# Latent attention with a quantised gate: the first output-projection pieces inside the last head, later bulk loads, gate and projection in alternating quarters

## Chip, cores, metric

One Trainium2 chip; the kernel runs on all eight of its cores. A pair of cores shares one of the four sequences, and each core takes half of its query rows (1024 of 2048). Every core runs the same program on its own data, and there is no exchange between cores. The metric is the device time of the slowest core in microseconds (us); lower is better.

## What is computed

The reference normalises x, runs causal attention with low-rank queries and a shared latent for keys and values, projects the heads' outputs back to the model width, and multiplies the result by a gate: SiLU of a linear layer whose weights are 4-bit integers with one scale and zero per 128 inputs.

```python
xn = layernorm(x)                                   # (4, 2048, 4096)
c_q, c_kv = xn @ w_q_down, xn @ w_kv_down           # widths 1536 and 512
# 32 heads of width 128 (+64 rotary): softmax(q k^T / sqrt(192)), causal, times v
out = heads.transpose(0, 2, 1, 3).reshape(b, s, H * DV)
s = out @ w_out                                     # 4096 x 4096, the "projection"
w = qweight * scales + scaled_zeros                 # 4096 x 4096, int32 in memory
g = silu(xn @ w.T + bias)                           # the "gate"
x = x + s * g
```

## The kernel before

Four stages run one after the other: normalisation with the latent projections (to about 165 us), the query down-projection, the 32 heads of attention (to about 1300 us), and the last stage, projection and gate in 16 column groups `oc` of 256 output columns.

In the **attention stage** a head has eight query tiles of 128 rows, taken in the order `ORDER = (7, 0, 6, 1, 5, 2, 4, 3)`; tile i meets 256(i+1) keys. For each, TensorE writes the scores (`scores`, L719/L720), VectorE masks them and takes the maximum (`maxima`, L842/L845), ScalarE the exponentials into `P` (`exponentials`, L913), the SP queue turns `P` into `PT` with a DMA transpose (L1014), and TensorE multiplies `PT` with the values (`values`, L733) four tiles later (`LAG = 4`). VectorE divides four tiles' outputs by their sums into `o_row` (L859), and SP turns that into `oT` (`turn_outputs`, L989). A next head's key, query and value projections fill the gaps; head 31 has no next head. The last four `values` of head 31 stand behind its last scores, with the first quarter of projection 0 between them (L795).

In the **last stage** both products have 32 blocks of 128 inputs; they go in four quarters `kc` of eight blocks, and a quarter is 64 matmuls of 256 columns over the eight row tiles. Before the change one group does its four projection quarters (L1072, banks 0 to 3), then its four gate quarters (L1091, banks 4 to 7), then the next group follows. With b = 4 oc + kc counting quarters:

- Projection weights: GpSimd's queue loads quarter b, 1 MB of float32 cast to bfloat16, into `wo_r[b % 4]` (L1053) once the quarter of four before is used.
- Gate weights: 1 MB of integers into `q_st[b % 2]` (ScalarE's queue at L959 for b = 0 and 1, then SP at L995), dequantised by VectorE into `w_nat[b % 2]` (`dequantise`, L1152), turned by SP into `wg_r[b % 4]` by two DMA transposes (`turn_weights`, L1002).
- The gate's other operand is the normalised input in `xnT`, which attention's buffers displaced: 8 MB come back from `xn_scr` in four 2 MB quarters on ScalarE's queue (`load_quarter`, L918), each when the buffers under it are free.
- After projection oc ScalarE copies banks 0 to 3 into `s_keep` (L1125, semaphore `sp_cp`); after gate oc VectorE adds the bias (L1163), ScalarE takes SiLU (L1129), VectorE multiplies and adds x (L1172, L1176), and ScalarE's queue stores the rows (L1113) and loads later ones (L1108).

All engines run fixed lists in order. For the change three lists matter. **ScalarE** does the six small and large loads at L959 to L963 inside head 31, then after its last exponentials the four `load_quarter`, then the first four row loads `x_t` (L1108), then the copies of projection 0. **SP** does the turns of `P` in order of the exponentials, after them output half 62, weights quarter 0, output half 63, weights quarter 1. **TensorE** waits at quarter 3 of projection 0 for output half 63, since that quarter reads heads 24 to 31.

```python
            load_quarter(0)                    # ScalarE, behind its last exponentials
            ac.wait_ge(s_mm, 20 * H)
            load_quarter(1)
            ac.wait_ge(pv_mm, NSLOT)
            load_quarter(2)
            ac.wait_ge(o_ld[1], 16 * H)
            load_quarter(3)
```

Of the kernel before, what the change touches and what calls it, by code (L numbers as in the profile page):

```python
# [18 lines left out]
NT = 1024  # L19
# [115 lines left out]
def build_nc():  # L135
# [25 lines left out]
    with ExitStack() as top:  # L161
# [70 lines left out]
        wo_r = [at(f"wo_r{k}", [128, 2048], BF16, R2 + 4 * KB * k) for k in range(4)]  # L232
        q_st = [at(f"q_st{k}", [128, 2048], I32, R2 + 16 * KB + 8 * KB * k) for k in range(2)]
# [19 lines left out]
        def bank(k):  # L253
            return ps_all[:, 512 * k:512 * k + 512]

# [381 lines left out]
        def _(pe):  # L637
# [100 lines left out]

            pe.wait_ge(a_trcp, 16)
# [47 lines left out]
            pe.wait_ge(s_exp, NSLOT)  # L787
            pe.wait_ge(o_ld[0], 16 * 31)
            pe.wait_ge(o_ld[1], 16 * 31)
            pe.wait_ge(wo_ld[0], 16)  # L790
            for rt in range(8):
                if rt % 2 == 0:
                    values(NSLOT - LAG + rt // 2)
                for k in range(8):
                    mm = pe.matmul(bank(rt // 2)[:, (rt % 2) * 256:(rt % 2) * 256 + 256],  # L795
                                   oT[:, k * NT + rt * 128:k * NT + rt * 128 + 128],
                                   wo_r[0][:, k * 256:k * 256 + 256],
                                   start=(k == 0 and rt % 2 == 0), stop=False, skip_group_check=True)
            mm.then_inc(wo_used, 1)
# [78 lines left out]
        def _(ac):  # L878
# [42 lines left out]

            ac.wait_ge(xs_st, 16)
# [5 lines left out]
            for h in range(H):  # L928
                more = h + 1 < H
                for p in range(8):  # L930
# [25 lines left out]
                    if h == H - 1 and p == 1:  # L956

                        for b in range(2):
                            ac.dma_start(out=q_st[b][:].rearrange("p (t n) -> p t n", t=4),  # L959
                                         in_=q_t[0, b].rearrange("t k p n -> p (t k) n")  # L960
                                         ).then_inc(qs_ld[b], 16)
                            ac.dma_start(out=scz[b][:], in_=scz_t[b]).then_inc(sz_ld[b], 16)
                            ac.dma_start(out=bias_bc[b][:],  # L963
                                         in_=bias_t[b:b + 1, :].to_broadcast([128, 256])
                                         ).then_inc(b_ld[b], 16)

            load_quarter(0)
# [3 lines left out]
            load_quarter(2)  # L971
            ac.wait_ge(o_ld[1], 16 * H)
            load_quarter(3)

        @blk.sync
        def _(sp):
# [14 lines left out]

            def turn_weights(b):
                sp.wait_ge(w_deq, b + 1)
                if b + 2 < 64:
                    sp.dma_start(out=q_st[b % 2][:].rearrange("p (t n) -> p t n", t=4),  # L995
                                 in_=q_t[(b + 2) // 4, (b + 2) % 4].rearrange("t k p n -> p (t k) n")).then_inc(qs_ld[b % 2], 16)
# [27 lines left out]
            turn_outputs(2 * H - 1)  # L1024
            turn_weights(1)
# [18 lines left out]
        def _(gp):  # L1044
            gp.wait_ge(pj_mm, own_groups_done(31))
            for b in range(64):
                if b >= 4 and b % 4 < 3:
                    gp.wait_ge(wo_used, 3 * (b // 4 - 1) + b % 4 + 1)
                elif b >= 4:
                    gp.wait_ge(sp_mm, b - 3)  # L1050
                if b == 2:
                    gp.wait_ge(s_exp, NSLOT)
                gp.dma_start(out=wo_r[b % 4][:].rearrange("p (k n) -> p k n", k=4),  # L1053
                             in_=wout_t[b // 4, b % 4].rearrange("k p a n -> p k (a n)")).then_inc(wo_ld[b % 4], 16)

        @blk.tensor
        def _(pe):
            for oc in range(16):
                for kc in range(4):
                    b = 4 * oc + kc  # L1060
                    if b == 0:
                        continue
                    if b == 3:
                        pe.wait_ge(o_ld[0], 16 * H)
                        pe.wait_ge(o_ld[1], 16 * H)
                    pe.wait_ge(wo_ld[b % 4], 16 * (b // 4 + 1))
                    for rt in range(8):
                        if kc == 0 and rt % 2 == 0:
                            pe.wait_ge(sp_cp, 4 * (oc - 1) + rt // 2 + 1)
                        for k in range(8):  # L1070
                            K = 8 * kc + k
                            mm = pe.matmul(bank(rt // 2)[:, (rt % 2) * 256:(rt % 2) * 256 + 256],  # L1072
                                           oT[:, K * NT + rt * 128:K * NT + rt * 128 + 128],
                                           wo_r[b % 4][:, k * 256:k * 256 + 256],
                                           start=(K == 0 and rt % 2 == 0), stop=(K == 31),
                                           skip_group_check=True)
                        if kc == 3 and rt % 2 == 1:
                            mm.then_inc(sp_mm, 1)
                    if kc < 3:
                        mm.then_inc(wo_used, 1)  # L1080
# [149 lines left out]
```

## Time and profile before

| | us |
|---|---|
| median of 3 runs (2226.51 to 2231.51) | 2229.29 |
| the profiled execution's own time | 2225.85 |
| its span on the slowest core (core 3) | 2224.3 |
| spans of the eight cores | 2219.5 to 2224.3 |
| TensorE matmuls busy | 2100.3 (94%) |
| VectorE busy | 1094.7 (49%) |
| ScalarE busy | 692.4 (31%) |

The spans of all eight cores lie within 5 us, so one core's trace speaks for all. TensorE is the engine that is nearly always busy; the 40-slice row of the page shows one place behind the start where it is not, the three slices from about 1223 to 1390 us, where attention ends and the last stage begins. The mean granted TensorE clock is 0.980 to 0.988 on all cores.

### The profile page before, as it was taken

To read this page: it belongs to the slowest core of one execution; us is meant where nothing else is said; L and a number is where in the kernel's file an instruction comes from. 1 tells how busy PE (TensorE), PEld (TensorE's weight loads), DVE (VectorE), ACT (ScalarE), POOL (GpSimd) and SP (SyncE) were. 2 spreads that over 40 slices of the span, in tenths; PEclk is the share of its full clock that TensorE was granted. 3 is DMA by queue.
4 is the path that set the end of the run, shared out by engine and by line. 5 is a ranking of instruction groups with operands and counts; after the bars stand their busy time and mean duration, and the time that the engine had idled before them with its cause. 6 is when DMAs were issued, how large, how long until landed. Compare 5 with 4: busy or idle time off the path is not lost.

```text
span 2224.3 us, 48870 instructions; the slowest of 8 cores (2219.5 to 2224.3 us)
## 1 busy us (share of the span) xinstructions
PE 2100.3 (94%) x19040; PEld 1600.7 (72%) x19040; DVE 1094.7 (49%) x2288; ACT 692.4 (31%) x1099; POOL 82.5 (4%) x134
## 2 busy tenths in 40 slices
PE   1999999999999999999999648999999999999998
PEld 1788444666666666666666447888888888888887
DVE  3784000566666666666666514444444444443442
ACT  2464000555555555555555401000000000000000
POOL 0000000000000000000000000000000000000000
PEclk9999999999999999999999879999999999999999
DMA  9757643699999898988887899999989999999992
GB/s 217 254 202 182 138 77 56 96 136 137 136 137 133 137 135 138 136 133 133 132 130 129 149 217 213 197 189 193 193 193 193 194 193 193 193 193 179 196 202 53
DMA packets 620833, 358.06 MB, mean 161 GB/s; under 512 B 497088, under 2 KB 567104, under 8 KB 614464
## 3 DMA queue, kind: packets, MB, share of 16 engines
q1 hardware_dynamic: 536992, 232.37, 57.7%
q0 software_dynamic: 43008, 78.13, 24.3%
q10 hardware_dynamic: 40608, 44.44, 7.2%
q8 instruction: 157, 2.57, 0.5%
q14 instruction: 68, 0.56, 0.1%
HBM read 286.17 MB, written 25.17 MB: 140 GB/s over the span
## 4 chain that ended last, share of the span: by engine, by line
PE 91%; DMA 4%; SPq 3%; issue 1%; DVE 1%; ACT 0%; ACTq 0%; DVEq 0%; POOLq 0%
PE ps_all L1091 19%; PE ps_all L1072 19%; PE ps_all L603 7%; PE ps_all L657 7%; PE ps_all L719 6%; PE ps_all L733 6%; PE ps_all L720 6%; PE ps_all L677 5%; PE ps_all L666 5%; PE ps_all L689 4%; PE ps_ka L562 3%; PE ps_kb L564 3%; SPq L1002 2%; DMA xa<-x_ln 2%; PE ps_x L548 1%; DMA wkv_bf<-wkv_t 1%
## 5 line engine op out<-in xcount | busy, mean ns | idle before, releaser
L1091 PE MATMUL ps_all<-wg_r,xnT 128*128 128x256 bf16 x4096 | 452.2, 273 | 7.4 <-DMA wg_r<-w_nat 7.4
L1072 PE MATMUL ps_all<-wo_r,oT 128*128 128x256 bf16 x4032 | 445.2, 273 | 14.7 <-DMA oT<-o_row 14.7
L1152 DVE TENSOR_SCALAR w_nat<-q_st,scz 128x128 bf16<-128x128 int32 x1024 | 267.5, 343 | 370.4 <-DMA wg_r<-w_nat 370.4
L1091 PEld LDWEIGHTS ps_all<-wg_r,xnT 128*128 128x128 bf16 x4096 | 401.8, 98 | 55.2 <-issue 7.7
L1072 PEld LDWEIGHTS ps_all<-wo_r,oT 128*128 128x128 bf16 x4032 | 395.6, 98 | 61.7 <-issue 15.0
L913 ACT ACTIVATE P<-ps_all,negm 128x2048 bf16<-128x2048 f32 (+7 forms) x256 | 313.3, 1225 | 246.0 <-DVE negm L845 246.0
L845 DVE TENSOR_REDUCE negm<-ps_all 128x1 f32<-128x2048 f32 (+7 forms) x256 | 347.7, 1358 | 81.7 <-PE ps_all L720 64.8
L719 PE MATMUL ps_all<-kn,qn 128*128 128x512 bf16 (+1 forms) x640 | 230.4, 360 | 11.5 <-ACT P L913 7.1
L720 PE MATMUL ps_all<-krT,qr 128*128 128x512 bf16 (+1 forms) x640 | 225.3, 360 | 0.0
L842 DVE TENSOR_TENSOR ps_all<-ps_all,mask_sb 128x256 f32<-128x256 f32 x256 | 110.1, 430 | 184.9 <-PE ps_all L720 181.9
L733 PE MATMUL ps_all<-v,PT 128*128 128x128 bf16 x2304 | 173.4, 221 | 25.7 <-DMA PT<-P 22.7
L733 PEld LDWEIGHTS ps_all<-v,PT 128*128 128x128 bf16 x2304 | 150.0, 99 | 65.1 <-issue 27.9
L1129 ACT ACTIVATE gb_t<-gb_t 128x512 f32<-128x512 f32 x64 | 40.4, 631 | 457.2 <-DVE gb_t L1163 415.7
L657 PE MATMUL ps_all<-c_qT,wh 128*128 128x512 bf16 x768 | 176.2, 379 | 0.0
L603 PE MATMUL ps_all<-xnT_own,wqd_bf 128*128 128x512 bf16 x768 | 166.1, 379 | 1.6 <-ACT c_qT L464 1.6
L1125 ACT CAST s_keep<-ps_all 128x512 bf16<-128x512 f32 x64 | 37.3, 588 | 338.8 <-PE ps_all L1072 338.8
L603 PEld LDWEIGHTS ps_all<-xnT_own,wqd_bf 128*128 128x128 bf16 x768 | 75.1, 98 | 91.8 <-issue 1.7
L677 PEld LDWEIGHTS ps_all<-wh,c_kvT 128*128 128x128 bf16 x2048 | 123.7, 98 | 22.6 <-issue 0.2
L677 PE MATMUL ps_all<-wh,c_kvT 128*128 128x128 bf16 x2048 | 135.1, 219 | 0.1
L666 PE MATMUL ps_all<-c_kvT,wh 128*128 128x512 bf16 x512 | 131.1, 379 | 1.4 <-ACT qn L893 1.4
L562 PE MATMUL ps_ka<-wkv_bf,xnT_own 128*128 128x288 bf16 x512 | 129.6, 289 | 0.0
L564 PE MATMUL ps_kb<-wkv_bf,xnT_own 128*128 128x288 bf16 x512 | 129.5, 289 | 0.0
(64 smaller groups left out, 1491.6 us busy)
## 6 DMA issues: line engine op xcount, KB each, us to landing
q_st<-q_t SPq DMA_DIRECT2D x62, 1024.0 KB, 9.7
xa<-x_ln SPq DMA_DIRECT2D x32, 1024.0 KB, 7.1
wo_r<-wout_t POOLq DMA_DIRECT2D x64, 512.0 KB, 11.9
wh<-wh_t POOLq DMA_DIRECT2D x32, 640.0 KB, 8.6
x_t<-x_ln ACTq DMA_DIRECT2D x64, 256.0 KB, 4.4
out_own<-x_t ACTq DMA_DIRECT2D x64, 256.0 KB, 3.6
wqd_bf<-wqd_t POOLq DMA_DIRECT2D x12, 1024.0 KB, 8.1
xn_scr<-xnT_own SPq DMA_DIRECT2D x1, 8192.0 KB, 28.9
```

The costliest lines, as they stand in the source:

```text
L603: mm = pe.matmul(bank(5 + n % 2), wqd_bf[(m + 2) % 4][:, K * 128:K * 128 + 128], xnT_own[:, K * NT + t * 512:K * NT + t * 512 + 512], star ...
L657: mm = pe.matmul(out, wh[h % 2][:, K * 128:K * 128 + 128], c_qT[:, K * NT + t * 512:K * NT + t * 512 + 512], start=(K == 0), stop=(K == 11))
L666: mm = pe.matmul(out, wh[h % 2][:, 1536 + K * 128:1536 + K * 128 + 128], c_kvT[:, K * SEQ + t * 512:K * SEQ + t * 512 + 512], start=(K == ...
L677: mm = pe.matmul(out[:, u * 128:u * 128 + 128], c_kvT[:, K * SEQ + pos * 128:K * SEQ + pos * 128 + 128], wh[h % 2][:, 2048 + K * 128:2048 ...
L719: pe.matmul(out, q_n, kk, start=True, stop=False)
L720: pe.matmul(out, q_r, rr, start=False, stop=True).then_inc(s_mm, 1)
L733: mm = pe.matmul(bank(7)[:, (p % 4) * 128:(p % 4) * 128 + 128], PT[i][:, j * 128:j * 128 + 128], v[h % 2][:, pos[j] * 128:pos[j] * 128 + 128],
L845: ve.tensor_reduce(negm[h % 2][:, p:p + 1], ps_all[:, 512 * fb:512 * fb + 256 * (i + 1)], axis=AX.X, op=ALU.max, negate=True).then_inc(s_m ...
L913: ac.activation(P[i][:], ps_all[:, 512 * fb:512 * fb + 256 * (i + 1)], AF.Exp, bias=negm[h % 2][:, p:p + 1], accum_out=sums[h % 2][:, p:p ...
L1072: mm = pe.matmul(bank(rt // 2)[:, (rt % 2) * 256:(rt % 2) * 256 + 256], oT[:, K * NT + rt * 128:K * NT + rt * 128 + 128], wo_r[b % 4][:, k ...
L1091: mm = pe.matmul(bank(4 + rt // 2)[:, (rt % 2) * 256:(rt % 2) * 256 + 256], xnT[:, K * NT + rt * 128:K * NT + rt * 128 + 128], wg_r[b % 4] ...
L1152: op = ve.tensor_scalar(out=w_nat[b % 2][:, w:w + 128], in0=q_st[b % 2][:, w:w + 128], scalar1=scz[oc % 2][:, col:col + 1], scalar2=scz[oc ...
```

## The change

- GpSimd loads projection quarters 0 and 1 one head earlier (after head 30's projections) into two new tiles `wo_first`, which lie over weights of the heads that are then free. Quarter 2 is loaded where 0 and 1 were; quarters 3, 4 and 5 wait together for the last exponentials.
- TensorE does four row tiles of projection quarter 0 and of quarter 1 inside head 31, and the other four, and quarter 2, around and behind its last `values`. Projection now writes banks 5, 6, 0, 1 (`P_BANKS`), gate banks 2, 3, 4, 7 (`G_BANKS`).
- ScalarE loads only one quarter of integers inside head 31. The second, and the four quarters of `xnT`, wait until SP has turned weights quarter 0 (`wT_ld[0]`). The quarters of gate inputs are taken in the order `KC = (1, 2, 0, 3)`. The second scale and bias loads follow the last quarter.
- SP loads the third quarter of integers behind output half 63, not ahead of weights quarter 0.
- Last stage: project(0, 3), project(1, 0), project(1, 1), gate(0, 0), project(1, 2), gate(0, 1), gate(0, 2), gate(0, 3), project(1, 3); from then on one quarter of gate oc and one of projection oc + 1 in turns; group 15 ends with four gate quarters.

Core of the diff:

```diff
+KC = (1, 2, 0, 3)
+P_BANKS = (5, 6, 0, 1)
+G_BANKS = (2, 3, 4, 7)
...
@@ TensorE, inside and behind head 31 @@
-            pe.wait_ge(s_exp, NSLOT)
-            pe.wait_ge(o_ld[0], 16 * 31)
-            pe.wait_ge(o_ld[1], 16 * 31)
-            pe.wait_ge(wo_ld[0], 16)
-            for rt in range(8):
-                if rt % 2 == 0:
-                    values(NSLOT - LAG + rt // 2)
...
+                    if not more and p == 3:
+                        copied_out(own_groups_done(h) - 1)
+                        pe.wait_ge(o_ld[0], 16 * 24)
+                        pe.wait_ge(o_ld[1], 16 * 24)
+                        pe.wait_ge(wo_ld[0], 16)
+                        project_outputs(0, range(0, 4))
+                    if not more and p == 4:
+                        pe.wait_ge(wo_ld[1], 16)
+                        project_outputs(1, range(0, 2))
+                    if not more and p == 5:
+                        project_outputs(1, range(2, 4))
+            pe.wait_ge(s_exp, NSLOT - 1)
+            project_outputs(0, range(4, 8))
+            values(NSLOT - 4)
+            project_outputs(1, range(4, 8))
+            for s in range(NSLOT - 3, NSLOT):
+                values(s)
+            pe.wait_ge(wo_ld[2], 16)
+            project_outputs(2, range(0, 8))
...
@@ ScalarE @@
-                        for b in range(2):
...
+                        load_integers(0)
+                        ac.dma_start(out=scz[0][:], in_=scz_t[0]).then_inc(sz_ld[0], 16)
...
-            load_quarter(0)
+            ac.wait_ge(wT_ld[0], 32)
+            load_integers(1)
             ac.wait_ge(s_mm, 20 * H)
             load_quarter(1)
             ac.wait_ge(pv_mm, NSLOT)
             load_quarter(2)
+            ac.wait_ge(wo_used, 2)
+            load_quarter(0)
             ac.wait_ge(o_ld[1], 16 * H)
             load_quarter(3)
+            ac.dma_start(out=scz[1][:], in_=scz_t[1]).then_inc(sz_ld[1], 16)
...
@@ GpSimd @@
-            gp.wait_ge(pj_mm, own_groups_done(31))
+            gp.wait_ge(pj_mm, own_groups_done(30))
             for b in range(64):
-                if b >= 4 and b % 4 < 3:
+                if b == 2:
+                    gp.wait_ge(pj_mm, own_groups_done(31))
+                if b == 3:
+                    gp.wait_ge(s_exp, NSLOT)
+                if b >= 6 and b % 4 < 3:
...
@@ TensorE, last stage @@
+            project(0, 3)
+            project(1, 0)
+            project(1, 1)
+            gate(0, 0)
+            project(1, 2)
+            for kc in range(1, 4):
+                gate(0, kc)
+            project(1, 3)
+            for oc in range(1, 16):
                 for kc in range(4):
...
+                    gate(oc, kc)
+                    if oc < 15:
+                        project(oc + 1, kc)
...
@@ VectorE @@
             dequantise(0)
-            dequantise(1)
 
             ve.wait_ge(s_exp, NSLOT)
...
+            dequantise(1)
             dequantise(2)
```

How the order moves on the two engines that meet at `sp_cp`. First **ScalarE**, from its last exponentials (`P`) to the copies of projection 0 (`s_keep`); `q_st` are integers, `xnT` the gate's inputs, `x_t` rows of x. Before:

```order
L913 ACTIVATE P_110,sums_53<-ps_all,negm_51 128x1024 [waits s_max,pt_ld3]
L918 DMA xnT<-xn_scr 128x8x1024
L918 DMA xnT<-xn_scr 128x8x1024 [waits s_mm]
L918 DMA xnT<-xn_scr 128x8x1024 [waits pv_mm]
L918 DMA xnT<-xn_scr 128x8x1024 [waits o_ld1]
L1108 DMA x_t_140<-x_ln 128x2x256 [waits o_done]
L1108 DMA x_t_141<-x_ln 128x2x256
L1108 DMA x_t_142<-x_ln 128x2x256
L1108 DMA x_t_143<-x_ln 128x2x256
L1125 CAST s_keep<-ps_all 128x512 [waits sp_mm] x4
```

And with the change:

```order
L944 ACTIVATE P_110,sums_53<-ps_all,negm_51 128x1024 [waits s_max,pt_ld3]
L954 DMA q_st_130<-q_t 128x4x512 [waits wT_ld0]
L949 DMA xnT<-xn_scr 128x8x1024 [waits s_mm]
L949 DMA xnT<-xn_scr 128x8x1024 [waits pv_mm]
L949 DMA xnT<-xn_scr 128x8x1024 [waits wo_used]
L949 DMA xnT<-xn_scr 128x8x1024 [waits o_ld1]
L1009 DMA scz_134<-scz_t 128x128
L1010 DMA bias_bc_136<-bias_t 128x256
L1164 DMA x_t_142<-x_ln 128x2x256 [waits o_done]
L1164 DMA x_t_143<-x_ln 128x2x256
L1164 DMA x_t_144<-x_ln 128x2x256
L1164 DMA x_t_145<-x_ln 128x2x256
L1181 CAST s_keep<-ps_all 128x512 [waits sp_mm] x4
```

A 1 MB load stands in front of the four 2 MB quarters, two small loads behind them, and the whole list is released by the turned weights (`wT_ld0`); the copies still stand last.

Then **TensorE** at the start of the last stage; `wo_r` marks a projection quarter, `wg_r` a gate quarter. Before:

```order
L1072 MATMUL ps_all<-wo_r_126,oT 128x256 [waits o_ld0,o_ld1,wo_ld3]
L1072 MATMUL ps_all<-wo_r_126,oT 128x256 x63
L1091 MATMUL ps_all<-wg_r_136,xnT 128x256 [waits xr_ld0,wT_ld0]
L1091 MATMUL ps_all<-wg_r_136,xnT 128x256 x63
L1091 MATMUL ps_all<-wg_r_137,xnT 128x256 [waits xr_ld1,wT_ld1]
L1091 MATMUL ps_all<-wg_r_137,xnT 128x256 x63
L1091 MATMUL ps_all<-wg_r_138,xnT 128x256 [waits xr_ld2,wT_ld2]
```

And with the change:

```order
L1109 MATMUL ps_all<-wo_r_126,oT 128x256 [waits o_ld0,o_ld1,wo_ld3]
L1109 MATMUL ps_all<-wo_r_126,oT 128x256 x63
L1109 MATMUL ps_all<-wo_r_123,oT 128x256 [waits wo_ld0,sp_cp]
L1109 MATMUL ps_all<-wo_r_123,oT 128x256 x15
L1109 MATMUL ps_all<-wo_r_123,oT 128x256 [waits sp_cp]
```

Directly behind the last quarter of projection 0 now stands the first quarter of projection 1, which waits for ScalarE's copies (`sp_cp`); the gate's first quarter used to stand there and waits for none.

## Rows read from the trace of the kernel before

**Rows 1.** The page's chain that ended last, by engine.

```profile
PE 91%; DMA 4%; SPq 3%; issue 1%; DVE 1%; ACT 0%; ACTq 0%; DVEq 0%; POOLq 0%
```

**Rows 2.** Busy time by stretch; the last three columns: granted clock, DMA share, GB/s.

```profile
1245.00:1262.00 17.00, 10.27 (x66) 5.69 (x63) 9.77 (x12) 5.97 (x10) 1.49 (x2) 0.80 0.99 181
1274.00:1303.00 29.00, 13.67 (x106) 11.26 (x107) 9.90 (x37) 1.21 (x2) 1.48 (x2) 0.64 1.01 205
1284.00:1345.00 61.00, 33.12 (x273) 28.04 (x272) 6.75 (x25) 0.27 (x1) 2.96 (x4) 0.75 1.17 225
1406.00:2200.00 794.00, 794.00 (x7276) 711.67 (x7274) 341.31 (x1050) 68.81 (x113) 39.71 (x53) 1.00 1.05 186
```

**Rows 3.** Waits of TensorE, 1150 to 1390 us: total, times, longest.

```profile
PE ps_all L733 <- DMA PT<-P: 22.7, 2, 13.1
PE ps_all L1072 <- DMA oT<-o_row: 14.7, 1, 14.7
PE ps_all L1091 <- DMA wg_r<-w_nat: 7.4, 1, 7.4
```

**Rows 4.** The chain of waits, the four gate quarters of one group: start, length.

```profile
1406.34 27.95 PE ps_all L1091 x256
```

**Rows 5.** Timeline of TensorE: start, length, line, operation, idle time before and its releaser.

```profile
1247.56 0.61 PE L733 MATMUL ps_all<-v,PT 128*128 128x128 bf16 x8
...
1298.75 1.01 PE L733 MATMUL ps_all<-v,PT 128*128 128x128 bf16 x8 [13.14 <-DMA PT<-P]
...
1331.26 9.40 PE L1072 MATMUL ps_all<-wo_r,oT 128*128 128x256 bf16 x64 [14.74 <-DMA oT<-o_row]
1340.49 14.14 PE L1091 MATMUL ps_all<-wg_r,xnT 128*128 128x256 bf16 x128
1362.03 16.36 PE L1091 MATMUL ps_all<-wg_r,xnT 128*128 128x256 bf16 x128 [7.40 <-DMA wg_r<-w_nat]
```

**Rows 6.** Timeline of the SP queue: start and length of each issue.

```profile
1278.41 8.00 SPq L989 DMA_TRANSPOSE oT<-o_row  x1
...
1287.11 27.89 SPq L1002 DMA_TRANSPOSE wg_r<-w_nat  x2
...
2087.00 10.00 SPq L1002 DMA_TRANSPOSE wg_r<-w_nat  x2
```

**Rows 7.** The same of ScalarE (ACT) and its queue (ACTq).

```profile
1245.38 0.44 ACTq L959 DMA_DIRECT2D q_st<-q_t  x1
...
1274.31 1.11 ACT L913 ACTIVATE P<-ps_all,negm 128x1024 bf16<-128x1024 f32 x1 [10.84 <-DVE negm L845]
...
1331.54 13.10 ACTq L1108 DMA_DIRECT2D x_t<-x_ln  x4
1344.73 1.28 ACT L1125 ACT_TABLE_LOAD   x1 [69.21 <-issue]
```

**Rows 8.** ScalarE's bulk loads: issue ns and starts, each followed by its landing.

```profile
L918 ACTq DMA_DIRECT2D xnT<-xn_scr x2: 383/465/547, 1274.3 to 1274.8; - x2
DMA to landing us min/median/max: 14.3/21.2/28.1
...
L918 ACTq DMA_DIRECT2D xnT<-xn_scr x1: 366/366/366, 1299.8 to 1299.8; - x1
DMA to landing us min/median/max: 23.0/23.0/23.0
...
L918 ACTq DMA_DIRECT2D xnT<-xn_scr x1: 367/367/367, 1331.1 to 1331.1; - x1
DMA to landing us min/median/max: 22.1/22.1/22.1
...
L1108 ACTq DMA_DIRECT2D x_t<-x_ln x4: 597/3049/6317, 1331.5 to 1340.4; - x4
```

**Rows 9.** Landing of the turns of P, 1140 to 1220 us.

```profile
DMA to landing us min/median/max: 2.8/4.6/8.9
```

**Rows 10.** Waits of ScalarE, 1390 to 2225 us.

```profile
ACT gb_t L1129 <- DMA out_own<-x_t: 29.3, 11, 6.8
```

More of the change, by code:

```diff
@@ L232, in build_nc @@
         wo_r = [at(f"wo_r{k}", [128, 2048], BF16, R2 + 4 * KB * k) for k in range(4)]
+        wo_first = [at(f"wo_first{k}", [128, 2048], BF16, R5 + (10, 0)[k] * KB) for k in range(2)]
         q_st = [at(f"q_st{k}", [128, 2048], I32, R2 + 16 * KB + 8 * KB * k) for k in range(2)]
@@ L737, in values, with project_outputs @@
                 mm.then_inc(pv_mm, 1)
+            def project_outputs(b, rts):
+                for rt in rts:
+                    for k in range(8):
+                        K = 8 * b + k
+                        mm = pe.matmul(bank(P_BANKS[rt // 2])[:, (rt % 2) * 256:(rt % 2) * 256 + 256],
+                                       oT[:, K * NT + rt * 128:K * NT + rt * 128 + 128],
+                                       output_weights(b)[:, k * 256:k * 256 + 256],
+                                       start=(K == 0 and rt % 2 == 0), stop=False, skip_group_check=True)
+                if 7 in rts:
+                    mm.then_inc(wo_used, 1)
             pe.wait_ge(a_trcp, 16)
@@ new lines, in project @@
+            def project(oc, kc):
+                b = 4 * oc + kc
+                pe.wait_ge(wo_ld[b % 4], 16 * (b // 4 + 1))
+                for rt in range(8):
+                    if kc == 0 and rt % 2 == 0:
+                        pe.wait_ge(sp_cp, 4 * (oc - 1) + rt // 2 + 1)
+                    for k in range(8):
+                        K = 8 * kc + k
+                        mm = pe.matmul(bank(P_BANKS[rt // 2])[:, (rt % 2) * 256:(rt % 2) * 256 + 256],
+                                       oT[:, K * NT + rt * 128:K * NT + rt * 128 + 128],
+                                       output_weights(b)[:, k * 256:k * 256 + 256],
+                                       start=(K == 0 and rt % 2 == 0), stop=(K == 31),
+                                       skip_group_check=True)
+                    if kc == 3 and rt % 2 == 1:
+                        mm.then_inc(sp_mm, 1)
+                if kc < 3:
+                    mm.then_inc(wo_used, 1)
@@ new lines, in gate @@
+            def gate(oc, kc):
+                b = 4 * oc + kc
+                if oc == 0:
+                    pe.wait_ge(xr_ld[KC[kc]], 16)
+                pe.wait_ge(wT_ld[b % 4], 32 * (b // 4 + 1))
+                for rt in range(8):
+                    if kc == 0 and rt % 2 == 0 and oc >= 1:
+                        pe.wait_ge(gb_add, 4 * (oc - 1) + rt // 2 + 1)
+                    for k in range(8):
+                        K = 8 * KC[kc] + k
+                        mm = pe.matmul(bank(G_BANKS[rt // 2])[:, (rt % 2) * 256:(rt % 2) * 256 + 256],
+                                       xnT[:, K * NT + rt * 128:K * NT + rt * 128 + 128],
+                                       wg_r[b % 4][:, k * 256:k * 256 + 256],
+                                       start=(kc == 0 and k == 0 and rt % 2 == 0), stop=(kc == 3 and k == 7),
+                                       skip_group_check=True)
+                    if kc == 3 and rt % 2 == 1:
+                        mm.then_inc(gp_mm, 1)
+                if kc < 3:
+                    mm.then_inc(wg_used, 1)
@@ L1124, in _ @@
                         ac.wait_ge(y_mul, 4 * (oc - 1) + b + 1)
-                    ac.copy(s_keep[:, b * 512:b * 512 + 512], bank(b)).then_inc(sp_cp, 1)
+                    ac.copy(s_keep[:, b * 512:b * 512 + 512], bank(P_BANKS[b])).then_inc(sp_cp, 1)
                 for b in range(4):
```

83 lines of the change are left out of this document (20 added, 63 removed).

## The prediction

> **What bounds the kernel now.** I read the chain first: TensorE carries 91% of it [rows 1], so time is to be won only where TensorE is idle or slow. The stretches show where: from 1406 to 2200 us it is busy 794.00 of 794.00 us at full clock, while from 1245 to 1303 us it is busy about half, at a granted clock of 0.64 to 0.80 [rows 2]. A group's four gate quarters take 27.95 us there [rows 4], so one quarter is 6.99 us and one matmul 0.109 us. TensorE's waits name what it lacks in the seam: 22.7 us for turned `P`, 14.7 us for the last turned outputs, 7.4 us for turned gate weights [rows 3]. All three are DMA transposes of SP, and all are late for one reason: they share the DMA engines with bulk loads. The turn of the last `P` holds TensorE 13.14 us [rows 5] beside four loads, where such turns land in 4.6 us (median) in the heads before [rows 9]; a pair of weight turns takes 27.89 us to issue in the seam and 10.00 us later on [rows 6].
>
> **The yardstick.** Before, projection 0, gate 0 and projection 1 are done at 1406.3 us, where gate 1 starts [rows 4]. The changed kernel has done the same work when its project(1, 3) ends. Behind that point both run the same quarters without a wait, so the difference of these two times is the gain.
>
> **Step 1, head 31.** After the values of head 30 (1248.2 [rows 5]) TensorE now has 64 projection matmuls (7.0 us), the scores of four tiles (18 groups of 256 keys, two matmuls each: 3.9 us) and 32 half-size value matmuls (1.8 us): last scores at 1261, and with some 3 us for maximum and exponentials (the last of these lasts 1.11 us and started at 1274.31 [rows 7]) the last `P` is ready at 1264 instead of 1275.4. Only one integer load and one projection load are then in flight, so I take 4.6 us for its turn [rows 9]; the other end is the 23 us that 13.14 us of waiting imply. TensorE meanwhile does 64 more matmuls and the values, to 1272, then quarter 2, to 1279. The two earlier projection loads replace the head weights that no head 32 and 33 need: 0 to 1 us.
>
> **Step 2, first turned weights and last outputs.** VectorE dequantises quarter 0 by 1268. SP's pair of turns runs beside the three projection loads that GpSimd issues at 1264. It costs 27.89 us with four kinds of traffic and 10.00 us with steady traffic [rows 6]; I take 12 us, near the latter, because ScalarE's queue is silent: issued by 1280, landed by 1284, output half 63 right behind, 1285. TensorE waits 6 us for it (before 14.74 [rows 5]), then does project(0, 3): 1293, with a slow start.
>
> **Step 3, the new wait.** project(1, 0) reuses the banks of projection 0 and waits for ScalarE's copies. Before, 28 us of gate stood there. ScalarE reaches the copies only after it has issued everything ahead of them, and issuing isn't free: with one 2 MB quarter outstanding (issued 1331.1, landed 1353.2 [rows 8]) its four row loads took 13.10 us to issue, single ones up to 6.32 us against 0.60 [rows 7, 8], though two quarters in a row took 0.38 and 0.55 us [rows 8]. I read this as a queue that takes about one quarter and two commands more, then lets ScalarE go on only as it drains. It let go at 1344.6, 8.5 us before the quarter landed. In the changed order a 1 MB load, **four** quarters, two small loads and four row loads stand ahead of the copies, all released at 1284.
>
> How long do these take? Until the last quarter has landed, the DMA engines must bring 1 + 8 MB on ScalarE's queue, 2 MB of integers on SP's, two projection quarters (0.5 MB written each) and about 0.6 MB of turns: 12.6 MB of 1,048,576 bytes, 13.2 million bytes. At the 225 GB/s of 1284 to 1345 us [rows 2] that is 59 us: 1343. Less 8.5 us is 1334; the table load (1.28 us [rows 7]) and a copy bring project(1, 0) to 1337. TensorE stands still for some 44 us, and the wait moves from DMA transposes to ScalarE. Bounds: at 14.05 us a quarter (the pair's 28.1 us [rows 8]) the same point comes at 1284 + 7 + 56 - 6 = 1341; at the 23.0 us of one quarter [rows 8] at 1284 + 7 + 92 - 6 = 1377; at 269 GB/s (as far above 225 as the 181 of another stretch [rows 2] lies below) at 1327. I take 1337, since the mean over 61 us is nearest to what is asked.
>
> The Trainium skill's page DMA: Bandwidth & Descriptors, section Issuing engines are not separate DMA queues, says that transfers from SP, ScalarE and GpSimd run on the same 16 engines and interleave, so a later start only moves the load. The trace agrees so far as the landing of a 2 MB quarter goes from 14.3 to 23.0 us with what is beside it [rows 8]; by that rule alone the result would be rival A.
>
> **Sum.** From 1337 eight quarters, 55.9 us, plus the slow clock after a long idle: 64 matmuls took 9.40 us at 1331 where 7.0 is their time [rows 5], so 2.3 us. End at 1395, against 1406.3: 11 us gained. The profiled execution took 2225.85 us, so 2214.9; on the median of 2229.29 it is 2218.
>
> **At no cost.** From gate 1 on quarters alternate. Each weight tile is still needed 49 us after it is freed. ScalarE's copies, however, are now due 14 us after a gate block ends, not 56 us. Its stores and loads hold it up to 6.8 us then [rows 10], so some 5 us of cover are left; were it gone, each group would pay the excess. At the end of group 15 four gate quarters follow each other; the turns of its last two quarters have no loads beside them, and 20 us. The order `KC` and the banks cost nothing by themselves.
>
> **Rivals.**
>
> - **A, the queue takes all (0.17).** ScalarE issues its twelve loads in some 6 us, as the two quarters at 1274 suggest [rows 8]; the slow row loads speak against it [rows 7]. Then TensorE goes on at 1295, and the turned weights of quarter 3 decide: 1.5 MB of turns, 12 MB of loads and 3 MB of others behind 1284, 17.3 million bytes, 77 us, 1361. With gate(0, 3), project(1, 3) and the slow start, 1378: 28 us gained, 2201.
> - **B, the held loads come too late: slower (0.21).** Same mechanism as the forecast, at the pace of the quarter that took 23.0 us [rows 8]. It decides from the point at which ScalarE is free after 1346: then project(1, 0) starts past 1348 and nothing is left. At its end, 1377, project(1, 3) ends at 1436: 30 us lost, 2259; half way, 2238. For it speaks that turns and integer loads of SP lie beside all four quarters; against it that GpSimd is nearly silent while TensorE waits.
> - **C, the turns are not early (0.10).** The three projection loads at 1264 hit the turn of the last `P`, as the four at 1276 did. It lands 10 to 15 us later, the bulk is released as much later, and the 11 us are gone: 2226 to 2232.
>
> **Numbers.** The forecast (0.52) is 2218, its own range 2208 to 2226 from project(1, 0) starting between 1327 and 1345. With A and half of B the range is 2200 to 2239. About 0.2% (4.5 us) is what a measurement of this kernel can tell. Faster by more: A and most of the forecast, 0.61; within: the rest of it, most of C and the edge of B, 0.18; slower: 0.21.
>
> **What would show it.** In the changed profile: TensorE's largest wait is project(1, 0) for `s_keep`, 35 to 50 us, and its waits for turned `P` and outputs are under 10 us together. ScalarE's queue shows quarters or row loads that take 5 us and more to issue, ended 1330 to 1340. The steady part stays without waits. Wrong would be: copies within 10 us of project(0, 3) (then A); a last `P` turned after 1275 (C); waits of TensorE inside the alternating part, which no term here pays.

## The result, and the profile after

The changed kernel took 2218.94 and 2217.88 us, against 2226.51 to 2231.51 us for the kernel before: a ratio of 0.9952, 95% interval 0.9933 to 0.9970. (Two more of its runs, 2461.41 and 2365.38 us, were disturbed on one die and are left out; with them the median of four reads 2292.16.) That is 10.7 us less, where 11 were forecast; the interval allows 7 to 15. The profiled execution took 2218.94 us, its slowest core is core 6 with a span of 2217.4 us.

Where TensorE waits from 1150 us on, the same view as [rows 3], after:

```profile
PE ps_all L1109 <- ACT s_keep L1181: 42.6, 1, 42.6
PE ps_all L1109 <- DMA oT<-o_row: 2.9, 1, 2.9
PE ps_all L757 <- ACT P L944: 1.9, 1, 1.9
PE ps_all L732 <- ACT P L944: 1.7, 2, 1.2
PE ps_all L746 <- DMA PT<-P: 1.5, 2, 1.1
```

The three waits of before, 44.8 us for turned `P`, turned outputs and turned weights, have shrunk to 1.5 and 2.9, and none for weights. In their place stands one wait that wasn't there, nearly as long as they were together: 42.6 us (38.5 to 45.3 us over the eight cores) of project(1, 0) for ScalarE's copies. What ScalarE did meanwhile is in its timeline (start, length, instruction):

```profile
1289.30 0.39 ACTq L954 DMA_DIRECT2D q_st<-q_t  x1
1289.77 30.93 ACTq L949 DMA_DIRECT2D xnT<-xn_scr  x4
1320.72 3.78 ACTq L1009 DMA_DIRECT2D scz<-scz_t  x1
1324.54 4.88 ACTq L1010 DMA_DIRECT2D bias_bc<-bias_t  x1
1329.50 9.76 ACTq L1164 DMA_DIRECT2D x_t<-x_ln  x4
1339.34 1.28 ACT L1181 ACT_TABLE_LOAD   x1 [67.12 <-issue]
1340.63 2.05 ACT L1181 CAST s_keep<-ps_all 128x512 bf16<-128x512 f32 x4
```

It computes nothing for 67 us. For 50 of them it issues loads: a list of eleven commands without a gap, in which even a scale load of 64 KB takes 3.78 us, and behind the last of them come the table load and the copies. The four quarters by themselves (issue times min/median/max, then landing):

```profile
L949 ACTq DMA_DIRECT2D xnT<-xn_scr x4: 657/9446/11116, 1289.8 to 1310.0; - x4
...
DMA to landing us min/median/max: 26.0/33.4/34.1
```

The first quarter is issued in 0.66 us, the others take about 10 each. A stretch to set beside [rows 2] (columns as there), and the chain by engine beside [rows 1]:

```profile
1284.00:1345.00 61.00, 15.51 (x110) 12.09 (x109) 12.48 (x48) 3.34 (x5) 1.49 (x2) 0.61 1.06 270
...
1406.00:2200.00 794.00, 794.00 (x7275) 711.67 (x7274) 345.45 (x1064) 64.49 (x112) 38.68 (x52) 1.00 0.95 188
```

```profile
PE 91%; DMA 4%; ACTq 2%; issue 1%; DVE 1%; ACT 0%; SPq 0%; DVEq 0%; POOLq 0%
```

The DMA engines moved 270 GB/s in the seam, not 225, and from 1406 us on TensorE is busy throughout, in turns as in blocks. In the chain SP's queue has given its 3% up and ScalarE's (ACTq) has come in with 2%.

**The same core, side by side.** The rows of before are of core 3. On core 3 of the changed kernel (span 2216.8 us) the wait for the copies is 45.32 us. TensorE's timeline there:

```profile
1288.54 7.15 PE L1109 MATMUL ps_all<-wo_r,oT 128*128 128x256 bf16 x64 [2.12 <-DMA oT<-o_row]
...
1341.00 15.88 PE L1109 MATMUL ps_all<-wo_r,oT 128*128 128x256 bf16 x128 [45.32 <-ACT s_keep L1181]
...
1391.65 7.15 PE L1109 MATMUL ps_all<-wo_r,oT 128*128 128x256 bf16 x64
1398.64 7.15 PE L1129 MATMUL ps_all<-wg_r,xnT 128*128 128x256 bf16 x64
```

Gate 1 starts at 1398.64 against 1406.34 [rows 4]. That is 7.7 us, not 11, but the two executions are not aligned. The head projection with `wh` and `c_kvT` between 1100 and 1200 us, untouched by the change, stands 3.5 us later after than before. First before, then after (first and last start):

```profile
L677 PE MATMUL ps_all<-wh,c_kvT x256: 219/219/219, 1102.1 to 1192.3; 128*128 128x128 bf16 x128
```

```profile
L690 PE MATMUL ps_all<-wh,c_kvT x256: 219/219/219, 1105.6 to 1195.8; 128*128 128x128 bf16 x128
```

Against that mark project(1, 0) starts at 1337.5 (forecast 1337) and the seam is done at 1395.1 (forecast 1395): 11.2 us gained. The same reading on each of the eight cores gives 7.1 us (core 6) to 12.5 us (cores 5 and 7), 10.1 on average.

**Where the 11 us came from.** Hardly from less waiting. The seam of core 3, from 1245 us of before (1248.5 of after, by the mark) to the start of gate 1, first before, then after (columns as in [rows 2]):

```profile
1245.00:1406.34 161.34, 108.93 (x894) 89.92 (x892) 58.25 (x174) 16.23 (x26) 8.15 (x11) 0.81 1.09 210
```

```profile
1248.50:1398.64 150.14, 98.72 (x909) 84.77 (x907) 48.28 (x135) 17.34 (x30) 6.66 (x9) 0.85 0.91 198
```

TensorE is idle 52.4 us before and 51.4 after. It is busy 108.9 us before and 98.7 after, with about as many matmuls (894 and 909; the 909 hold some of head 30, which by the mark ends 1.3 us later here). Counted from the first scores behind the last `wh` matmul, it is 893 matmuls in 108.87 us against 892 in 97.33. Over the eight cores, counted so, TensorE is busy 6.2 to 11.4 us less (8.9 on average); its idle time changes by 1.5 us more to 3.9 us less (1.8 less on average). Before, the idle time lay in pieces of 3 to 15 us, and the matmuls between them ran at a granted clock of 0.64 to 0.80 [rows 2]: 64 of them took 9.40 us instead of 7.0 [rows 5]. Inside head 31, 16 projection matmuls took 3.62 us before, nearly twice the 1.91 us of after on the same core, as 1.2 GHz is half of 2.4:

```profile
1277.42 3.62 PE L795 MATMUL ps_all<-wo_r,oT 128*128 128x256 bf16 x16
```

```profile
1260.13 1.91 PE L757 MATMUL ps_all<-wo_first,oT 128*128 128x256 bf16 x16
```

After, nearly all of the idle time lies in one piece, and only what follows that piece is slow. On core 3 ten of the eleven microseconds are matmuls that now run at 2.4 GHz and not partly at 1.2.

### The profile page after: what moved, and what is told of

Read it like the earlier page. It is cut to its first block, busy times and chain, and to the rows that moved or that the text cites. A ratio compares the mean times of both kernels' runs of the same rounds, so it can differ in the third digit from the quotient of the medians.

```text
span 2217.4 us, 48729 instructions; the slowest of 8 cores (2209.4 to 2217.4 us)
## 1 busy us (share of the span) xinstructions
PE 2083.0 (94%) x18896; PEld 1595.4 (72%) x19040; DVE 1095.4 (49%) x2288; ACT 687.7 (31%) x1099; POOL 82.3 (4%) x134
## 4 chain that ended last, share of the span: by engine, by line
PE 91%; DMA 4%; ACTq 2%; issue 1%; DVE 1%; ACT 0%; SPq 0%; DVEq 0%; POOLq 0%
PE ps_all L1129 20%; PE ps_all L1109 19%; PE ps_all L616 7%; PE ps_all L670 7%; PE ps_all L733 6%; PE ps_all L746 5%; PE ps_all L690 5%; PE ps_all L732 5%; PE ps_all L679 5%; PE ps_all L702 4%; PE ps_ka L575 3%; PE ps_kb L577 3%; DMA xa<-x_ln 2%; ACTq L949 1%; DMA PT<-P 1%
## 5 line engine op out<-in xcount | busy, mean ns | idle before, releaser
L1109 PE MATMUL ps_all<-wo_r,oT 128*128 128x256 bf16 x3904 | 439.7, 274 | 45.5 <-ACT s_keep L1181 42.6
L1129 PE MATMUL ps_all<-wg_r,xnT 128*128 128x256 bf16 x4096 | 456.8, 273 | 0.0
L1109 PEld LDWEIGHTS ps_all<-wo_r,oT 128*128 128x128 bf16 x3904 | 383.1, 98 | 92.6 <-issue 46.0
L732 PE MATMUL ps_all<-kn,qn 128*128 128x512 bf16 (+1 forms) x576 | 204.6, 355 | 6.8 <-ACT P L944 2.5
L1219 DVE TENSOR_TENSOR gb_t<-ps_all,bias_bc 128x512 f32<-128x512 f32 x64 | 44.3, 692 | 267.4 <-PE ps_all L1129 264.1
```

The source lines that it names most:

```text
L732: pe.matmul(out, q_n, kk, start=True, stop=False)
L1109: mm = pe.matmul(bank(P_BANKS[rt // 2])[:, (rt % 2) * 256:(rt % 2) * 256 + 256], oT[:, K * NT + rt * 128:K * NT + rt * 128 + 128], output_ ...
L1129: mm = pe.matmul(bank(G_BANKS[rt // 2])[:, (rt % 2) * 256:(rt % 2) * 256 + 256], xnT[:, K * NT + rt * 128:K * NT + rt * 128 + 128], wg_r[b ...
```

## Experiments

Each kernel is an edit of the changed one. "Sum" is what TensorE waits in the seam for copies, `xnT`, turned weights, turned `P` and last outputs; the changed kernel has 47.0 us. All of it is of the profiled core. The sum of e10 leaves out a stop of 19.8 us that no semaphore explains.

| kernel | ratio to before (95%) | copies | xnT | weights | P | outputs | sum |
|---|---|---|---|---|---|---|---|
| changed | 0.9952 (0.9933 to 0.9970) | 42.6 | 0 | 0 | 1.5 | 2.9 | 47.0 |
| e1_copies_early | 0.9899 (0.9864 to 0.9934) | 1.8 | 1.9 | 22.2 | 1.0 | 2.7 | 29.6 |
| e2_gates_first | 0.9909 (0.9895 to 0.9922) | 0 | 13.9 | 12.3 | 4.1 | 2.0 | 32.3 |
| e3_long_rows | 0.9920 (0.9908 to 0.9933) | 31.6 | 0 | 0 | 2.7 | 3.4 | 37.7 |
| e4_no_hold | 0.9937 (0.9925 to 0.9950) | 17.2 | 0 | 0 | 16.8 | 2.8 | 36.8 |
| e5_blocks | 0.9924 (0.9909 to 0.9938) | 0 | 17.2 | 13.0 | 2.8 | 2.5 | 35.5 |
| e6_rows_last | 0.9904 (0.9889 to 0.9918) | 27.9 | 0 | 0 | 2.0 | 5.5 | 35.4 |
| e7_no_hold_copies | 0.9875 (0.9862 to 0.9888) | 0 | 0 | 6.8 | 15.9 | 3.6 | 26.3 |
| e8_turn_first | 0.9865 (0.9848 to 0.9883) | 0.7 | 3.6 | 15.3 | 2.8 | 2.3 | 24.7 |
| e9_turn_first_rows | 0.9869 (0.9852 to 0.9885) | 0 | 0 | 21.2 | 1.8 | 2.5 | 25.5 |
| e10_turn_first_no_hold | 0.9946 (0.9925 to 0.9968) | 0 | 0 | 6.1 | 15.8 | 1.1 | 23.0 |
| e11_turn_first_blocks | 0.9916 (0.9901 to 0.9930) | 0 | 19.5 | 12.0 | 3.3 | 2.8 | 37.6 |

### Is it ScalarE, or the data?

**e1_copies_early** puts the copies of projection 0 between two quarters of the list.

```diff
+            for b in range(4):
+                ac.wait_ge(sp_mm, b + 1)
+                ac.copy(s_keep[:, b * 512:b * 512 + 512], bank(P_BANKS[b])).then_inc(sp_cp, 1)
             ac.wait_ge(wo_used, 2)
             load_quarter(0)
```

> The changed kernel with ScalarE's four copies of projection 0 put between its second and third 2 MB quarter; all loads stay on its queue. Theory Q (the wait at project(1, 0) is ScalarE being held in issuing its loads): the copies run right behind project(0, 3), near 1300 us, the 43 us wait shrinks to under 5 us, and new waits of 10 to 20 us in all appear at gate(0, 2) and gate(0, 3) for turned weights; time 20 to 30 us below the changed kernel, ratio to before about 0.983 to 0.987. Theory B (the DMA engines' bytes are the bound, whatever engine waits): TensorE's wait only moves to the turned weights and stays above 30 us, time within 8 us of the changed kernel, ratio 0.992 to 0.996.

```profile
1296.63 14.13 PE L1112 MATMUL ps_all<-wo_r,oT 128*128 128x256 bf16 x128 [1.77 <-ACT s_keep L1007]
...
1344.40 8.81 PE L1132 MATMUL ps_all<-wg_r,xnT 128*128 128x256 bf16 x64 [17.62 <-DMA wg_r<-w_nat]
...
1357.75 15.80 PE L1132 MATMUL ps_all<-wg_r,xnT 128*128 128x256 bf16 x128 [4.54 <-DMA wg_r<-w_nat]
```

The wait for the copies fell from 42.6 to 1.8 us with every load still in its place. So it was ScalarE's time, not late data. By the ratios the gain is 12 us against the changed kernel, where 20 to 30 were expected: the turned gate weights come next, 22.2 us, and 64 matmuls behind such a wait take 8.81 us, not 7.0. In the profiled executions the gain is 17.4 us, as much as the waits fell: on core 6, gate 1 starts 183.4 us behind the mark used above (1380.37, mark 1197.0), in the changed kernel 200.8 us (1399.27, mark 1198.5). The ratio shows less because one of the seven runs behind it took 2223.70 us, the others 2197.90 to 2202.11; why is open.

**e2_gates_first** leaves ScalarE alone and gives TensorE gate(0, 0) and gate(0, 1) ahead of project(1, 0).

```diff
-            project(1, 0)
-            project(1, 1)
             gate(0, 0)
-            project(1, 2)
...
+            gate(0, 1)
+            project(1, 0)
```

> The changed kernel with gate(0, 0) and gate(0, 1) ahead of project(1, 0), project(1, 1) and project(1, 2); ScalarE's list is unchanged. Theory Q: ScalarE is free at the same time as before (about 1339 us), and up to 14 us of gate work fit into the 43 us wait, as their turned weights and inputs land before it ends; the slow clock is paid twice, so 9 to 13 us below the changed kernel, ratio to before 0.989 to 0.991. Theory B: the gate quarters wait for the same bytes, and the time is that of the changed kernel within 4 us.

The wait for copies is gone, 26.2 us for `xnT` and turned weights come in its place: ratio 0.9909, level with e1.

**e6_rows_last** takes only the four row loads from in front of the copies.

```diff
-            ac.wait_ge(o_done, 2 * H)
-            for i in range(4):
-                load_rows(i)
...
+                if oc == 0:
+                    for i in range(4):
+                        load_rows(i)
```

> The changed kernel with the four first row loads issued behind ScalarE's copies of projection 0, not ahead of them. Nothing else moves. Theory Q, adding up issue times: ScalarE spends 9.2 us on these four issues ahead of the copies, so the wait at project(1, 0) falls from 43 to 32 to 35 us and the time by 8 to 10 us, ratio to before 0.990 to 0.992. If ScalarE is held by the quarters as a whole and the row loads only show it, the wait stays within 3 us.

```profile
1327.75 16.41 PE L1109 MATMUL ps_all<-wo_r,oT 128*128 128x256 bf16 x128 [27.87 <-ACT s_keep L1178]
```

14.7 us off the wait, more than expected and more than the 9.76 us that the four commands took, and the list also ran faster (the quarters 28.33 us, not 30.93).

### What holds ScalarE: pieces or bytes?

**e3_long_rows** stores the normalised rows so that a quarter is 128 pieces of 16 KB and not 1,024 pieces of 2 KB; the bytes are the same.

```diff
-                ac.dma_start(out=xnT[:, 8 * NT * kc:8 * NT * kc + 8 * NT].rearrange("p (k n) -> p k n", k=8),
-                             in_=xn_scr.rearrange("(k p) n -> p k n", p=128)[:, 8 * kc:8 * kc + 8, :]
+                ac.dma_start(out=xnT[:, 8 * NT * kc:8 * NT * kc + 8 * NT],
+                             in_=xn_scr[:, 8 * NT * kc:8 * NT * kc + 8 * NT]
```

> The changed kernel with the scratch copy of the normalised input laid out partition by partition, so that each 2 MB quarter is 128 pieces of 16 KB instead of 1024 of 2 KB; bytes, order and queues are the same. If ScalarE is held by the number of pieces its queue can hold, its quarters are issued in under 1 us each, the copies come at about 1302 us and the wait at project(1, 0) falls below 8 us, time 15 to 30 us below the changed kernel. If it is held by bytes on their way, the quarters still take 7 to 12 us each to issue and the time stays within 5 us of the changed kernel.

```profile
L948 ACTq DMA_DIRECT2D xnT<-xn_scr x4: 410/490/985, 1288.9 to 1291.1; - x4
...
L1162 ACTq DMA_DIRECT2D x_t<-x_ln x4: 1904/8695/15280, 1293.8 to 1313.1; - x4
```

Between the two expectations. All four quarters, 8 MB, are issued within 3 us, where in 2 KB pieces the second one alone held ScalarE for 8 us. So it isn't outstanding bytes that stop it. But the 256-piece row loads behind them took up to 15.28 us each, and the copies were not much earlier: 31.6 us of wait. What counts is consistent with a queue that lets a command in at once while fewer than some 1,500 pieces stand ahead of it: 512 (integers) + 1,024 (one quarter) went in at once in the changed kernel, and the next quarter was held; here the integers, four quarters, two small loads of 128 each and two rows of 256 make 1,792, less what had been served by then. It isn't a hard total: before, two quarters in a row, 2,048 pieces, went in within 0.55 us each [rows 8]. A held command then goes in only as pieces ahead are served; that a 16 KB piece takes longer to serve, and so holds the rows longer, is an explanation that no run tested.

### What the hold and the turns are worth

**e4_no_hold** drops ScalarE's wait for the first turned weights.

```diff
-            ac.wait_ge(wT_ld[0], 32)
             load_integers(1)
```

> The changed kernel without the hold: ScalarE issues its second integer load and the quarters right behind its last exponentials, not behind the first turned weights. Theory Q: its queue starts about 16 us earlier and is through with the list 8 to 14 us earlier, while the last turned P, the first turned weights and the last turned outputs come late (10 to 20 us more waiting for them, in the shade of ScalarE's list); time 4 to 12 us below the changed kernel. Rival H (the hold is what makes the change pay): TensorE's waits for turned P and outputs grow by 15 to 25 us and the time rises by 5 us or more, to that of the kernel before.

The turns of `P` are late again (16.8 us of waits, 22.7 before), but the list is issued that much earlier: 17.2 us for copies. By the numbers the hold costs a little more than it saves, 0.9937 against 0.9952, 3 us where theory Q asked for 4 to 12, and the intervals overlap: neither that it pays nor that it costs is shown.

**e7_no_hold_copies** is e4 with the copies of projection 0 ahead of the small loads and the row loads (behind the last quarter).

> No hold (as in e4), and ScalarE's copies put behind its fourth quarter, ahead of the two small loads and the row loads. The 17 us wait for the copies of e4 falls under 4 us; waits of up to 8 us for turned weights may appear instead. Time 8 to 15 us below e4, ratio to before 0.986 to 0.990. If it comes out below e1 (0.9899), holding the bulk costs more than it brings even where ScalarE is free; if above, the hold is worth its price once the copies are out of its way.

0.9875, level with e1 within the intervals: early copies are worth 14 us here too (against e4). Whether the hold pays once the copies are early stays open.

**e5_blocks** returns the last stage to blocks of four gate and four projection quarters, and keeps the rest of the change.

> The changed kernel up to project(0, 3), then blocks as in the kernel before: four gate quarters, four projection quarters, and so on. This undoes the alternation alone. Theory Q: the 43 us wait for the copies is gone, since the gates stand there again, and the gates wait for their turned weights instead, the last of which land near 1357 us; project 1 then follows as a block of 28 us behind gate(0, 3), which ends near 1364 us, so its end is 1392 to 1396 us against 1399: time 3 to 8 us below the changed kernel, ratio to before 0.992 to 0.994. If alternation is what pays, it is slower than the changed kernel by 5 us or more.

0.9924: by its number 6 us faster than in turns, though the intervals touch. In the changed kernel the turns give up the cover of the copies.

### Towards a better version

**e8_turn_first** is e1, with SP's turns of weights 1 to 3 issued ahead of the integer loads that it used to issue first.

```diff
-                if 1 <= b < 62:
+                if 4 <= b < 62:
                     load_integers(b + 2)
...
+                if 1 <= b < 4:
+                    load_integers(b + 2)
```

> e1 with SP turning weights quarters 1, 2 and 3 ahead of the integer loads of the quarters two later, not behind them. In e1 the turn of quarter 2 took 19.5 and 4.6 us to issue and TensorE waited 17.6 us for it. If 2 MB of integers ahead of the turns on SP's own queue delay it, the turned weights of quarter 2 come 5 to 10 us earlier and the time falls 3 to 8 us below e1, ratio to before 0.985 to 0.988. If the turns are delayed by ScalarE's quarters alone, the two waits together keep their 22 us within 3.

0.9865, the lowest number: 30 us below the kernel before. Its interval overlaps those of e1, e7 and e9, so it isn't shown to beat them. Turned weights cost 15.3 us, not 22.2.

**e9_turn_first_rows** adds the 16 KB pieces of e3, **e10_turn_first_no_hold** is e9 without the hold, **e11_turn_first_blocks** is e8 in blocks (the edit of e5). (Where the expectations of e9 and e11 write of 512-byte rows, they mean the 2 KB pieces of the changed kernel.)

> The early copies and the turns ahead of SP's integer loads (e8_turn_first) with the normalised rows laid out in 16 KB pieces (e3_long_rows). Theory one (pieces fill ScalarE's queue, bytes fill the engines): with the copies out already, the layout can only save engine time. 296 GB/s beside 276 over some 13 MB is 3 to 4 us of loads, so the turned gate weights, 15.3 us of waits in e8, come 0 to 4 us earlier: waits for turned weights 11 to 16 us, xnT 0 to 5 us, ratio to the kernel before 0.984 to 0.988. Rival: pieces of 16 KB are served ahead of the small packets of the turns, which get a smaller share of the engines than beside 512-byte rows; then the pair of turns behind the quarters takes over 25 us instead of 16.8 and 24.6, waits for turned weights 18 to 25 us, ratio 0.988 to 0.992.

0.9869, nothing beyond e8. SP's timeline shows what happened to the turned weights; first e8, then e9:

```profile
1305.19 16.80 SPq L1045 DMA_TRANSPOSE wg_r<-w_nat  x2
...
1323.29 24.58 SPq L1045 DMA_TRANSPOSE wg_r<-w_nat  x2
```

```profile
1306.30 26.12 SPq L1043 DMA_TRANSPOSE wg_r<-w_nat  x2
...
1335.19 13.72 SPq L1043 DMA_TRANSPOSE wg_r<-w_nat  x2
```

Beside 16 KB pieces the first pair of turns takes 26.12 us and not 16.80, then the next is quicker, 13.72 us and not 24.58: both pairs together take 39.8 us against 41.4. On all eight cores the first pair is slower and the second quicker. The rival of the expectation was right on the first pair (21.2 us of waits), the theory on the ratio, since the waits for `xnT` went away. In the profiled executions gate 1 even starts 3.4 us sooner by the mark than in e8 (1376.21, mark 1197.1, against 1378.25, mark 1195.7), though TensorE waits 0.8 us more: the wait for gate inputs is one piece of 21.25 us, not three. The Trainium skill's page DMA: Bandwidth & Descriptors, section Queues, rings and completion order, says that an engine takes its queues in turn, packet by packet. The first pair fits that, as small packets of the turns would lose ground where the other queue's packets are long; the second pair does not show it. All four quarters are also in flight earlier in e9, and in e7, with 2 KB pieces, a pair took 25.24 us as well. So the length of the pieces is not shown to be the cause.

> e9 without ScalarE's wait for the first turned weights: the bulk loads go out as soon as each operand is free. If the hold protects turns of P (the reason that the change gives it), TensorE waits 14 to 17 us for PT as in the two runs without it, but the gate's weights are then short by only some 7 us as in e7_no_hold_copies: sum of waits within 3 us of e9, ratio within 0.002 of e9. If instead the turns of P are short here too (16 KB pieces leave room), the waits for PT are under 8 us and the ratio is 0.980 to 0.984.

Both expectations failed: 0.9946. `PT` costs 15.8 us, as the first of them said, but the cores now spread from 2192.3 to 2216.0 us. Most of the spread follows the time at which the turned weights of gate(0, 2) come. SP's pair of turns for them took 45.26 us to issue on core 1, 44.74 on core 5 and 32.26 on core 6, the quickest; gate(0, 2) starts there at 1372.8, 1365.8 and 1351.4 us. On core 1, the slowest, part of that time does not look like a wait for weights, since TensorE stops ahead of it, within a projection quarter and for no semaphore of the program:

```profile
1332.21 1.36 PE L1111 MATMUL ps_all<-wo_r,oT 128*128 128x256 bf16 x11
1353.33 8.77 PE L1111 MATMUL ps_all<-wo_r,oT 128*128 128x256 bf16 x53 [19.76 <-issue]
```

The stop did not lengthen this execution: without it TensorE would have stood at gate(0, 2) until the same 1372.8 us. Cores 2 and 5, which have no long stop, wait 21.7 and 21.0 us for turned weights, and the table's 6.1 us is too small by the stop. Why the turns took so long is open. Both edits together do it, the hold dropped and the 16 KB pieces; e7, without the hold and with 2 KB pieces, waits 6.8 us for weights, e9, with both the hold and 16 KB pieces, 21.2.

> e8_turn_first (copies early, turns first, 512-byte rows) with the last stage in blocks: four gate quarters, then four projection quarters, everywhere. Tells what the turns (alternation) are worth by themselves once the wait for the copies is gone. Theory: nothing in the steady part, and in the seam they give TensorE 28 us of projection 1 to do before gate(0, 1) to gate(0, 3) need their quarters of xnT and their turned weights. In blocks gate(0, 0) must wait for xnT at 1300 and gate(0, 2) and gate(0, 3) for weights turned after 1320 and 1345; projection 1 then follows with nothing to wait for. gate(0, 3) can start only at 1348 at the earliest, then 7 + 28 us of work: project(1, 3) ends about 1384 to 1390, 8 to 14 us behind e8, ratio 0.990 to 0.993, waits for turned weights and xnT 25 to 33 us in sum. Rival: alternation itself is worth nothing, ratio within 0.001 of e8's 0.9865.

0.9916, and e8 beats it by 11 us. So the turns, which by the numbers cost about 6 us in the changed kernel (e5), are worth 11 us as soon as the copies are out early. And early copies bring nothing in blocks (0.9916 beside 0.9924), where gate 0 covers them. The two edits pay only together.

## Why the prediction was right

- **The one new wait (step 3)** is the core of it, and it came where and as large as said: 44 us forecast, 42.6 and 45.3 measured on cores 6 and 3 (38.5 at least), for `s_keep`, released at the end of ScalarE's list. e1, e2 and e6 confirm the cause: move the copies, TensorE's order or the last four commands, and the wait goes or shrinks.
- **The reading of the queue** ("about one quarter and two commands more") had the right size in 2 KB pieces and the wrong unit. e3 shows that it counts pieces: four quarters fit if each is cut into 128. (The list has eleven loads, not the twelve of rival A; no sum rests on that.)
- **Two terms of step 3 missed and cancelled.** On core 6 the list starts at 1289.3 and the last quarter lands at 1343.0 (issued 1310.0, 33.0 us later), 53.7 us where 59 were forecast; the engines moved 270 GB/s and not the 225 of [rows 2], and more than the 13.2 million bytes counted (270 times 53.7 is 14.5). But ScalarE was let go at 1339.3, only 3.7 us ahead of that landing, not 8.5. In sum 50.0 us of list, forecast 50: the mechanism was right, that its length came out to the microsecond is luck.
- **Steps 1 and 2, less exact.** The last exponentials of core 3 started at 1269.5 and lasted 1.1 us; less 3.5 that is 1267, against 1264 forecast. Two things make up the 3 us. Head 30 ended 1.3 us later by the mark (0.0 to 1.6 us over the eight cores), with 1.2 us more of waiting for turned `P` in it, while the earlier projection loads ran, for which 0 to 1 us was allowed. And TensorE waited 1.45 us for a turned `P` inside head 31, which the count of its work left out. The turn of the last `P` then took 7.9 us to land, not 4.6 (23.0 before), but TensorE had other work for most of it. In all, turned `P` cost 1.5 to 3.4 us and outputs 2.1 to 2.9, where 6 were allowed for the outputs. Project(0, 3) ended 1292.2 by the mark, forecast 1293: here too misses of some 3 us each way cancelled.
- **Slow clock:** behind the long wait 2.3 us were forecast; 128 matmuls took 16.15 us where 14.0 is their time, 2.15. What the prediction did not say is that nearly the whole gain would be of this kind. It opened with "time is to be won only where TensorE is idle or slow" and then costed the new order at full clock, piece by piece, so its sum was right, but it spoke of waits that shrink, and their total hardly did. That the gain on core 3, 11.2 us, is the forecast 11 is partly luck as well: the eight cores spread from 7.1 to 12.5.
- **What was put at nothing** held: no wait of TensorE behind 1345 us.
- **The rivals.** A needed a queue that takes all; e3 shows that not even 16 KB pieces make it so. B named the same mechanism at a slower pace, and the data themselves were never the limit (e1). C did not happen in its size: by the mark the last `P` was turned at 1275.2 on core 3, right at the 1275 that was to show C, yet TensorE waited only 0.75 us for it and the bulk was released at 1287.9, 1284.4 by the mark. What the Trainium skill says in the section cited ahead (DMA: Bandwidth & Descriptors, Issuing engines are not separate DMA queues), that loads run on the same 16 engines and interleave whichever engine starts them, held for the data (that a later start only moves the load was the prediction's own conclusion from it): with four quarters in flight each landed after 26.0 to 34.1 us, where 14.3 was the least in [rows 8]. Its next sentence, that issue time is usually small beside the transfer, doesn't hold here: the list took ScalarE 50.0 us to issue, and 53.7 us passed from its start to the landing of the last quarter.

**What stays open.** The exact depth of the queue (only its order, 1,500 pieces, was seen), whether SP's queue has the same, why the turns of e9 and e10 took as long as they did, and e8 with other places for the copies. The turned weights, 15 us, are what bounds e8.

## What to carry to other kernels

Count what an engine that also computes has to issue, in pieces and not in bytes, and what of its arithmetic stands behind it: a list of loads is a wait of its length for whoever needs the engine next. Reordering one engine's work moves the cover of another's: ask of each block that is moved what it was hiding. Look at TensorE's busy time too, not only at its waits: here the same idle time cost less in one piece than in many (97.33 us of matmuls against 108.87), since the matmuls behind each gap ran slow. And two edits that each look neutral or bad alone (turns, early copies) may pay only together, so try the pair before dropping either.

## What the runs showed of the hardware

- Eleven load commands held ScalarE 50 us; the same 2 MB took 0.66 us to issue into a short queue and 8 to 11 us into a full one, and 0.4 to 1.0 us when cut into 16 KB pieces.
- A pair of weight turns took 16.80 and then 24.58 us to issue beside loads in 2 KB pieces (e8), 26.12 and then 13.72 beside 16 KB pieces (e9), up to 45.26 in e10, and 10.00 in the steady part [rows 6].
- In e10 TensorE stood for 19.76 us in the middle of a run of matmuls. The DMA view of core 1 for 1350 to 1353 us has this line, the only packet of that queue since 1309:

```profile
q8 instruction: 1, 0.02, 1.9%
```

  TensorE went on at 1353.33. The Trainium skill's page Runtime: NRT & Kernel Launch, section Instruction fetch mechanics, says that engines fetch instructions in blocks of 16 KB through DMA; a block held up behind the bulk would look like this. On cores 4, 5 and 6 TensorE stops behind the same 11 matmuls of the same quarter, for 2.3, 2.9 and 1.7 us, so the stop belongs to a place in the program, as the end of a block would. It is still an inference, no run tested it, and it was this long on one core only.
